# Loading and splitting layer 0's first weights by head group, another order of its first products, and more warming steps, in a four-layer graph kernel on eight cores

## The chip, the cores and the metric

The kernel runs on the eight cores of one Trainium2 chip. Each core takes one of the eight graphs of the batch and runs the same program; the cores don't talk to each other. The metric is the device time of the slowest core, in microseconds (us).

## The reference

Four graph attention layers follow one another on x of 1024 nodes by 256 features, with a dense 1024 x 1024 adjacency for each graph. The change touches the first one only:

```python
Q = (x @ W_q + b_q).reshape(B, N, H, hd)        # H = 8 heads of hd = 32
K = (x @ W_k + b_k).reshape(B, N, H, hd)
V = (x @ W_v + b_v).reshape(B, N, H, hd)
scores = einsum('bihd,bjhd->bhij', Q, K) / sqrt(hd)
soul_bias = (x @ w_g[:D])[:, :, None] + (x @ w_g[D:])[:, None, :] + b_g
scores = scores + (soul_bias + log(adjacency + 1e-9))[:, None, :, :]
out = einsum('bhij,bjhd->bihd', softmax(scores), V).reshape(B, N, D) + x
```

The later three are a single-head attention with a masked line, a transformer layer with a feed-forward part, and an attention with an output projection and a layer norm. Inputs and outputs are float32.

## The kernel before, in words

Every engine has its instructions written out by hand in one block, in the order in which it runs them, and waits on semaphores. SyncE (SP) issues nearly all DMAs, in order, so what stands behind a waiting DMA waits too.

**Precision.** A float32 matrix is split into two float16 parts: ScalarE copies it to float16 ("hi"), VectorE subtracts that from the whole ("lo"). A product is then three float16 multiplies for each of two 128-row chunks of the depth, six in all, each with 512 columns (`TERMS`, line 523).

**The prologue** is all that lies ahead of layer 0's first attention step, and what the change is about. Its inputs are x transposed (`x_cols`, in two halves of 512 nodes), the weights of q, k and v (`w_first`, 256 KB each), the bias vectors (`vec`), the first 128 adjacency rows (`ring_adj`) and some bias rows. Its products go through four PSUM banks in the order that `projections` and `dense_ring` write down. `BY_GROUP` names the q and k products as (head group, q or k, half of the nodes); the first six of them are made ahead of attention: q of group 0 for the first half, k of group 0 for the first and the second half, k of group 1, q of group 1, and k of group 1 for the second half. Between them stand two "soul" products, which make the rows of `soul_bias` for each half of the nodes. Each result is copied out by ScalarE (`act_take_qk`, line 567, and `take_soul`), its lo part is made by VectorE (`dve_split_qk`, line 648, and `split_soul`, line 1603), and SP stacks the parts into `q_cat` and `k_cat` with three DMAs for each product (`sp_stack`, line 469). GpSimd issues four small DMAs for the soul rows (`pool_soul_rows`, lines 495 and 496), after it has split v's weights (line 746).

Layer 0's first score product (line 949) waits for nine stacking DMAs of head group 0, for the four soul DMAs, and for the split of the sixth q/k product. `keep_warm` runs float32 multiplies of the identity whose result nobody reads (line 1083); one step gives two records in the trace. `k_offset` (line 1622) makes one constant for layer 1 out of the bias rows. `FIRST_V` pairs of v tiles are multiplied ahead of attention, and `FIRST_PIECES` says at which attention step the rest of v and other products are made.

**Attention** then runs 64 units (8 heads x 8 row tiles of 128). In a step VectorE adds the log adjacency to a unit's scores and takes the row minimum (line 1421), ScalarE makes the exponentials (line 1280), TensorE transposes a previous unit (line 958) and multiplies it by v. Step s of VectorE is: score pass of unit s, then the v tile or other piece of step s - 1, then the copies of turned units.

Of the kernel before, what the change touches and what calls it, by code (L numbers as in the profile page):

```python
# [15 lines left out]
P = 128  # L16
CORES, N, D = 8, 1024, 256
# [14 lines left out]
SCALE = float(HD) ** -0.5  # L32
# [10 lines left out]
ALU = mybir.AluOpType  # L43
ACT = mybir.ActivationFunctionType
# [75 lines left out]
           {6: 0, 14: 1, 22: 2, 30: 3, 38: 4, 46: 5}]  # L120

FIRST_V = 2
FIRST_PIECES = {0: ("V", 2), 1: ("V", 3), 7: ("Q", 0), 11: ("Q", 1), 15: ("kw", 0)}

def turned_owner(a, u):
# [36 lines left out]
FIRST_QK = 6  # L164
# [12 lines left out]
def projections(ring, layer):  # L177

    def x_half(h):
        for i in (2 * h, 2 * h + 1):  # L180
            ring.add((layer, "xT", i), "act" if layer == 2 else "lo", split=True)

    if layer:
        x_half(0)
    if layer == 3:
        ring.add(("ffn", "down", 3), "dve")
    for i in range(8 if layer else FIRST_QK):
        if layer and i == X_HALF_AT[layer]:
            x_half(1)
        ring.add((layer, "qk", i), "lo", split=True)  # L190
        if layer == 0 and i == 1:
            for h in range(2):
                ring.add(("soul", h), "lo", split=True)

def dense_ring():
# [63 lines left out]
def graph_layers(nc, t):  # L260
# [7 lines left out]
    def sem(name):  # L268
# [7 lines left out]
    w_qkv = [sb("w_qkv0", [P, 3, 2, DC, D], F16),  # L276
             qkv_bytes[:, :].bitcast(F16).rearrange("p (i s c n) -> p i s c n", i=3, s=2, c=DC)]
# [33 lines left out]
    soul = flat[:, 0:N].bitcast(F16).rearrange("p (s n) -> p s n", s=2)  # L311
# [281 lines left out]
    def act_take_qk(act, ring, a, pieces):  # L593

        for i in pieces:
            g, m, _ = QK[STACK[a]][i]
            act_split(act, ring, (STACK[a], "qk", i), qk_half(STACK[a], i, 0), ACT.Identity,
                      bias=col(f"bk{a}" if m else f"sbq{a}", g))
# [60 lines left out]
    with nc.allow_non_contiguous_dma(reason="packed vectors, once"), nc.Block() as block:  # L659
        @block.sync  # L660
        def _(sp):
            for c in range(DC):
                sp.dma_start(x_cols[:, 0, c], t["x_cols"][:, 0, c]).then_inc(x_cols_in[c], 16)
            for i in range(2):
                sp.dma_start(w_first[:, i], t["w_first"][:, i]).then_inc(w_first_in[i], 16)
            sp.dma_start(vec[:, 0:NCOLS_IN], t["cols"]).then_inc(cols_in, 16)
            sp.dma_start(x_cols[:, 1], t["x_cols"][:, 1]).then_inc(x_cols_in[DC], 16)
            sp.dma_start(w_first[:, 2], t["w_first"][:, 2]).then_inc(w_first_in[2], 16)
            sp_load_adj(sp, 0)
            sp.dma_start(first_rows, t["rows"][0:FIRST_ROWS].partition_broadcast(P)).then_inc(rows_in, 16)  # L670
            sp_stack(sp, 0, 0, 0, (0,))
            sp_stack(sp, 0, 1, 0, (0,))
            sp_stack(sp, 0, 1, 0, (1,))
            sp_load_adj(sp, 1)
            sp_stack(sp, 0, 0, 1, (0,))
            sp_stack(sp, 0, 1, 1, (0, 1))
            sp.dma_start(fc_rows[:, :, :], t["fc_rows"]).then_inc(fc_in, 16)
            sp_load_adj(sp, 2)

            def pair_done(a, q):  # L680

                sp.wait_ge(v_low, v_low_before[a] + 16 * (q + 1))
                for i in range(2):
                    sp_load_adj(sp, STACK[a] * NT + 2 * q + 4 + i)

            LATE_BEHIND = {4: (0,), 8: (1, 2), 12: (3, 4), 20: (5,), 28: (6, 7), 36: (8,), 44: (9, 10), 52: (11,)}
            for u in range(0, UNITS, 4):
                sp_turn_unit(sp, 0, u)
                if u == 0:
                    sp_load_adj(sp, 3)  # L690
                if u == 8:
                    for g in range(2):
                        sp_stack_late_q(sp, g)
                    sp.dma_start(x_sb[:, :, :], t["x_rows"]).then_inc(x_in, 16)
                for i in LATE_BEHIND.get(u, ()):
                    sp_load_late(sp, i)
                if u == 60:
                    sp.dma_start(rows[:, 0:2], t["rows"][LATER_ROWS:LATER_ROWS + 2].partition_broadcast(P)
                                 ).then_inc(rows_in, 16)
                if u % 16 == 12:  # L700
                    pair_done(0, u // 16)
            for q in range(PAIRS):
                sp.wait_ge(v_low, UNITS + 2 * (q + 1))
                for i in range(2):
                    sp_load_adj(sp, NT + 2 * q + 4 + i)
                if q == 0:
                    sp.dma_start(rows[:, 2:], t["rows"][LATER_ROWS + 2:].partition_broadcast(P)).then_inc(rows_in, 16)
            sp_stack_first(sp, 2)
            sp_stack_rest(sp, 2)
            for u in range(0, UNITS, 4):  # L710
                if by_dma(1, u):
                    sp_turn_unit(sp, 1, u)
                if u == 4:
                    sp.dma_start(w_o_both[:, :, :, :], t["w_o"]).then_inc(w_o_in, 16)
                if u % 16 == 12:
                    pair_done(1, u // 16)
            sp.wait_ge(pe_pv, pvs_before[1] + GROUPS)
            sp.wait_ge(pe_turn, turn.filled((1, "R", GROUPS - 1)))
            for i in range(LATE_ENDS["qkv1"], len(LATE)):
                sp_load_late(sp, i)  # L720
            sp_stack_first(sp, 3)
            sp_stack_rest(sp, 3)
            for u in range(0, UNITS, 4):
                sp_turn_unit(sp, 2, u)
                if u % 16 == 12 and u < 32:
                    pair_done(2, u // 16)
            for start, end in ((0, 4), (4, 6), (6, NT)):

                sp.wait_ge(v_normed, 2 * NT + end)
                sp.dma_start(t["out"][:, start:end], y_sb[:, start:end]).then_inc(y_out, 16)  # L730
            sp.wait_ge(y_out, 48)
            sp.wait_ge(w_o_in, 16)

        @block.gpsimd
        def _(pool):
# [6 lines left out]
            pool.wait_ge(p_ones, 1)  # L742
            pool.memset(k_cat[ROWS:ROWS + SOUL_ROWS, :, :].bitcast(F32), TWO_ONES).then_inc(p_ones, 1)
            pool.wait_ge(p_ones, 2)
            pool.wait_ge(first_hi, 7)
            pool.tensor_tensor(w_qkv[0][:, 2, 1], w_first[:, 2], w_qkv[0][:, 2, 0], ALU.subtract).then_inc(v_lo_w, 1)
            own_steps = 0

# [181 lines left out]
        def _(pe):  # L930
# [149 lines left out]
            def keep_warm(steps):  # L1080

                for _ in range(steps):
                    pe.matmul(bank_o[:, 0:P], ident[:, :], ident[:, :], start=True, stop=True)
# [21 lines left out]
            def layer0_qk(pieces):  # L1105

                for i in pieces:
                    g, m, h = QK[0][i]
                    pe.wait_ge(first_lo, {(0, 0): 3, (1, 0): 4, (1, 1): 6}[m, h])
                    pe_qk(pe, dense, 0, (i,))  # L1110

            def soul_product(h):
# [3 lines left out]
                           lambda s, c: xT_first[:, s, c, h * HALF:(h + 1) * HALF])  # L1116

            pe.wait_ge(id_ready, 1)
            keep_warm(10)
            layer0_qk((0, 1))  # L1120
            soul_product(0)
            pe.wait_ge(first_lo, 6)
            soul_product(1)
            layer0_qk((2, 3, 4, 5))
            pe.wait_ge(v_lo_w, 1)
            for i in range(FIRST_V):
                pe_v(pe, 0, i)
# [97 lines left out]
        def _(act):  # L1225
# [77 lines left out]
                act.activation(xT_first[:, 0, chunks, h * HALF:(h + 1) * HALF], x_cols[:, h, chunks], ACT.Copy  # L1303
                               ).then_inc(first_hi, 1)

            def first_w(i):

                act.wait_ge(w_first_in[i], 16)
                act.activation(w_qkv[0][:, i, 0], w_first[:, i], ACT.Copy, scale=1.0 if i else SCALE
                               ).then_inc(first_hi, 1)  # L1310

            for c in range(DC):
                first_x(0, slice(c, c + 1), c)
            first_w(0)
            first_w(1)
            act.wait_ge(consts, SBQ_DONE)
            act_take_qk(act, dense, 0, (0,))
            for c in range(DC):
                first_x(1, slice(c, c + 1), DC)
            act_take_qk(act, dense, 0, (1,))  # L1320
            first_w(2)

            def take_soul(h):

                act_split(act, dense, ("soul", h), soul[:, 0, h * HALF:(h + 1) * HALF], ACT.Identity, bias=col("soul"))

            take_soul(0)
            take_soul(1)
            act_take_qk(act, dense, 0, (2,))
            log(0)  # L1330
            act_take_qk(act, dense, 0, (3, 4, 5))
            log(1)
# [65 lines left out]
        def _(dve):  # L1398
# [238 lines left out]
            dve.memset(vec[:, COLS["minus_half"]:COLS["minus_half"] + NT], -0.5).then_inc(consts, 1)  # L1637
            for c in range(DC):
                first_x(0, slice(c, c + 1), c + 1)
            dve.wait_ge(first_hi, 3)  # L1640
            dve.scalar_tensor_tensor(out=w_qkv[0][:, 0, 1], in0=w_first[:, 0], scalar=SCALE, in1=w_qkv[0][:, 0, 0],
                                     op0=ALU.mult, op1=ALU.subtract).then_inc(first_lo, 1)
            dve.wait_ge(first_hi, 4)
            dve.tensor_tensor(w_qkv[0][:, 1, 1], w_first[:, 1], w_qkv[0][:, 1, 0], ALU.subtract).then_inc(first_lo, 1)
            dve.wait_ge(cols_in, 16)
            for a in range(3):
                dve.tensor_scalar(vec[:, COLS[f"sbq{a}"]:COLS[f"sbq{a}"] + DC],
# [9 lines left out]
            for c in range(DC):  # L1657
                first_x(1, slice(c, c + 1), 5 + c)
            dve_split_qk(dve, dense, 0, (1,))
            k_offset()  # L1660
            split_soul(0)
            split_soul(1)
            dve_split_qk(dve, dense, 0, range(2, FIRST_QK))

            attention(0, {6: spread_kw,
                          HALF_FREE: lambda: dve_split_xT(dve, dense, 1, 0)})
# [169 lines left out]
```

## Time and profile before

| | us |
|---|---|
| median of 3 runs | 560.55 (560.39 to 570.4) |
| profiled execution, its own time | 561.14 |
| its slowest core, core 1, first to last instruction | 559.3 |
| spans of the eight cores | 554.1 to 559.3 |
| TensorE busy on core 1 | 515.5 (92%) |
| VectorE busy on core 1 | 468.0 (84%) |
| ScalarE busy on core 1 | 424.6 (76%) |

The profiled execution's time is a little longer than its slowest core's span, as it holds what lies around the program. The busy shares are means over the whole program; the prologue, the first 26 us, is a small part of it. Instructions are told by line of the kernel and tile.
### The profile page before, as it was taken

How to read it: one execution, taken by the hardware profiler on the slowest of the kernel's cores; microseconds unless marked ns; L12 is line 12 of the kernel's file. 1: busy time of each engine (PE TensorE's matmuls, PEld its weight loads, DVE VectorE, ACT ScalarE, POOL GpSimd, SP SyncE). 2: the span in 40 equal slices, each digit the busy share in tenths (PEclk: the TensorE clock that was granted, in tenths of full speed). 3: DMA queues.
4: the chain of work that ended last, by engine and by line, in shares of the span. 5: the costliest groups of instructions: out<-in, count | busy, mean ns of one | idle time of the engine just before them, and what ended most of it. 6: DMA issues, size and time to landing. Idle time of an engine off the chain costs nothing.

```text
span 559.3 us, 11656 instructions; the slowest of 8 cores (554.1 to 559.3 us)
## 1 busy us (share of the span) xinstructions
PE 515.5 (92%) x4378; PEld 348.9 (62%) x4378; DVE 468.0 (84%) x886; ACT 424.6 (76%) x734; POOL 303.7 (54%) x215
## 2 busy tenths in 40 slices
PE   7888999999998798989999999889999799999994
PEld 4456666666777684656767666545866466667662
DVE  4798999999669997898989999585348999899976
ACT  4488999998635546799999998585437999999970
POOL 5255366767754405998475804657033466674431
PEclk8998999999998999999999999999999999999998
DMA  6694977585504421716050414400018573643421
GB/s 200 187 194 113 273 124 166 120 185 99 134 1 141 150 77 57 207 28 125 15 131 9 84 71 55 150 3 2 2 57 206 76 152 77 147 73 65 77 59 75
DMA packets 102806, 58.24 MB, mean 104 GB/s; under 512 B 86720, under 2 KB 93632, under 8 KB 102624
## 3 DMA queue, kind: packets, MB, share of 16 engines
q1 hardware_dynamic: 102624, 57.45, 43.8%
q8 instruction: 35, 0.57, 0.5%
q14 instruction: 19, 0.16, 0.1%
q0 software_dynamic: 128, 0.07, 0.1%
HBM read 25.97 MB, written 1.05 MB: 48 GB/s over the span
## 4 chain that ended last, share of the span: by engine, by line
PE 59%; DVE 18%; ACT 13%; issue 6%; DMA 2%; SPq 0%; POOL 0%; DVEq 0%; POOLq 0%; ACTq 0%
PE bank_tr L958 18%; PE bank_sc L523 10%; PE bank_sc L949 9%; PE bank_o L1034 9%; DVE probs L1421 7%; ACT probs L1280 5%; PE bank_o L965 5%; PE bank_sc L1163 2%; DVE pt L625 2%; ACT pt L1244 2%; PE bank_tr L1073 2%; DVE pt L1478 2%; DVE pt L634 1%; DVE probs L1681 1%; DMA pt<-in_w_first 1%
## 5 line engine op out<-in xcount | busy, mean ns | idle before, releaser
L1421 DVE CUSTOM_DVE_ANT_0 probs<-bank_sc,ring_adj 128x1024 f32<-128x1024 f32 x168 | 203.1, 1216 | 2.7 <-PE bank_sc L949 2.1
L1280 ACT ACTIVATE probs<-probs,low_units 128x1024 f32<-128x1024 f32 x168 | 192.5, 1146 | 16.5 <-DVE low_units L1421 14.0
L958 PE MATMUL bank_tr<-ident,probs 128*128 128x128 f32 x1248 | 171.0, 278 | 16.4 <-ACT pt L1244 5.8
L958 PEld LDWEIGHTS bank_tr<-ident,probs 128*128 128x128 f32 x1248 | 141.2, 142 | 62.7 <-issue 21.1
L1478 DVE COPY pt<-bank_tr 128x512 f32<-128x512 f32 x152 | 104.5, 687 | 22.2 <-PE bank_tr L958 19.8
L949 PE MATMUL bank_sc<-k_cat,q_cat 96*128 96x512 f16 (+1 forms) x384 | 112.5, 383 | 7.8 <-DVE low_units L1421 5.1
L1244 ACT ACTIVATE pt<-bank_tr 128x512 f32<-128x512 f32 x168 | 97.6, 588 | 16.6 <-PE bank_tr L958 16.0
L1034 PE MATMUL bank_o<-pt,v_sb 128*32 128x256 f32 x1216 | 100.4, 384 | 0.0
L965 PE MATMUL bank_o<-pt,v_parts 128*32 128x256 f16 x480 | 65.0, 274 | 1.7 <-ACT pt L1244 1.7
L965 PEld LDWEIGHTS bank_o<-pt,v_parts 128*32 128x32 f16 x480 | 40.7, 96 | 31.9 <-issue 27.7
L949 PEld LDWEIGHTS bank_sc<-k_cat,q_cat 96*128 96x128 f16 (+1 forms) x384 | 34.5, 98 | 27.8 <-DVE low_units L1421 9.9
L1034 PEld LDWEIGHTS bank_o<-pt,v_sb 128*32 128x32 f32 x1216 | 39.4, 109 | 10.1 <-issue 6.1
L817 POOL TENSOR_SCALAR staged<-probs 128x1024 f16<-128x1024 f32 x12 | 12.5, 1044 | 49.8 <-ACT probs L1280 49.8
L567 ACT ACTIVATE pt<-bank_sc,vec 128x512 f16<-128x512 f32 x24 | 16.5, 687 | 21.2 <-PE bank_sc L523 21.1
L1280 ACT ACTIVATION_READ_ACCUMULATOR probs<-probs,low_units 128x1 f32 x168 | 32.2, 191 | 0.0
L625 DVE TENSOR_TENSOR pt<-pt 128x512 f16<-128x512 f32 x24 | 22.6, 967 | 10.4 <-ACT pt L574 10.3
L854 POOL TENSOR_TENSOR x_sb<-x_sb,rows 128x512 f32<-128x512 f32 x12 | 15.8, 1347 | 27.7 <-PE bank_sc L509 23.0
L837 POOL TENSOR_TENSOR small<-small,vec 128x4 f32<-128x4 f32 (+3 forms) x8 | 7.3, 909 | 41.3 <-DVE small L1549 41.3
L1163 PE MATMUL bank_sc<-v_sb,pt 128*128 128x256 f32 x128 | 29.0, 379 | 0.0
L573 ACT ACTIVATE pt<-bank_sc,vec 128x512 f16<-128x512 f32 x24 | 17.5, 730 | 14.9 <-PE bank_sc L523 9.3
L806 POOL TENSOR_TENSOR ring_adj<-ring_adj,col_row 128x1024 f32<-128x1024 f32 x8 | 19.0, 2372 | 16.3 <-ACT col_row L1236 16.2
L817 POOL TENSOR_SCALAR staged<-spare 128x1024 f16<-128x1024 f32 x12 | 12.5, 1044 | 26.9 <-ACT spare L1280 26.9
(140 smaller groups left out, 828.9 us busy)
## 6 DMA issues: line engine op xcount, KB each, us to landing
ring_adj<-in_adj SPq DMA_DIRECT2D x32, 512.0 KB, 4.8
q_cat<-pt SPq DMA_DIRECT2D x30, 128.0 KB, 2.9
staged<-in_w_late SPq DMA_DIRECT2D x15, 256.0 KB, 3.8
k_cat<-pt SPq DMA_DIRECT2D x18, 128.0 KB, 2.3
k_cat<-pt SPq DMA_DIRECT2D x9, 256.0 KB, 4.0
x_sb<-in_x_rows SPq DMA_DIRECT2D x1, 1024.0 KB, 7.0
rows<-in_rows SPq DMA_DIRECT2D x1, 896.0 KB, 6.5
pt<-in_w_first SPq DMA_DIRECT2D x3, 256.0 KB, 6.2
```

The lines of the kernel that those rows point to most:

```text
L523: last = pe.matmul(out, lhs(l, c), rhs(r, c), start=(k == 0), stop=(k == len(steps) - 1))
L625: dve.tensor_tensor(lo, whole, hi, ALU.subtract).then_inc(v_lo, 1)
L817: pool.tensor_scalar(hi, whole, 1.0, 0.0, ALU.mult, ALU.add).then_inc(p_hi, 1)
L949: last = pe.matmul(bank_sc[:, 2 * (u % 2) + h2, :], q_cat[0:rows, h, tile * P:(tile + 1) * P], k_cat[0:rows, h, h2 * HALF:(h2 + 1) * HALF] ...
L958: last = pe.transpose(bank_tr[:, turn.bank((*key, i)), q * P:(q + 1) * P], src[:, (4 * i + q) * P:(4 * i + q + 1) * P], ident[:, :])
L965: return pe.matmul(bank_o[0:HD, :], v_parts[:, v_part, m, group % 2, :], pt_parts[:, group % 2, :, p_part, m, :].rearrange("p (n j) q -> p ...
L1034: last = pe.matmul(bank_o[32 * j:32 * j + 32, :], v_sb[:, m, h * HD:(h + 1) * HD], pt[:, group % 2, :, m, :].rearrange("p (n j) q -> p n j ...
L1163: last = pe.matmul(bank_sc[:, gat_bank(n), 0:D], gat_pt[:, n % 2, m, :], v_sb[:, m, :], start=(m == 0), stop=(m == NT - 1))
L1244: act.activation(dst, bank_tr[:, turn.bank(key), :], ACT.Copy).then_inc(turn_free["act"], 1)
L1280: act.activation(probs_slot(a, s), probs_slot(a, s), ACT.Exp, scale=-1.0, bias=lift_slot(s) if by_dma(a, s) else low_slot(s), accum_out=su ...
L1421: dve.tensor_tensor_reduce(probs_slot(a, u), bank_sc[:, 2 * (u % 2):2 * (u % 2) + 2, :], ring_adj[:, tile % 4, :], -1.0, BIG, ALU.add, ALU ...
L1478: dve.tensor_copy(dst, bank_tr[:, turn.bank(key), :].rearrange("p (m n) -> p m n", n=P)).then_inc(turn_free["dve"], 1)
```

## The change

- The weights of q and k are loaded in two other pieces: first the columns of head group 0 (0 to 128) of both, then, behind the bias vectors and x's second half, the columns of group 1. ScalarE's copies and VectorE's splits follow the same pieces, so there are four of each with 256 columns and not two with 512.
- k's second half of group 0 is multiplied, copied out and split between the two soul products and not after both. v's weights are copied to float16 after that product's copy-out.
- 26 warming steps in place of 10.
- `k_offset` moves from between the splits to behind the last of them.
- One pair of v tiles is made ahead of attention in place of two; the second one is made at step 0 and the later ones a step later.

```diff
-FIRST_V = 2
-FIRST_PIECES = {0: ("V", 2), 1: ("V", 3), 7: ("Q", 0), 11: ("Q", 1), 15: ("kw", 0)}
+FIRST_V = 1
+FIRST_PIECES = {0: ("V", 1), 1: ("V", 2), 2: ("V", 3), 7: ("Q", 0), 11: ("Q", 1), 15: ("kw", 0)}
...
-        if layer == 0 and i == 1:
-            for h in range(2):
-                ring.add(("soul", h), "lo", split=True)
+        if layer == 0 and i in (1, 2):
+            ring.add(("soul", i - 1), "lo", split=True)
...
-            for i in range(2):
-                sp.dma_start(w_first[:, i], t["w_first"][:, i]).then_inc(w_first_in[i], 16)
+            sp.dma_start(w_first[:, 0:2, :, 0:P], t["w_first"][:, 0:2, :, 0:P]).then_inc(w_first_in[0], 16)
             sp.dma_start(vec[:, 0:NCOLS_IN], t["cols"]).then_inc(cols_in, 16)
             sp.dma_start(x_cols[:, 1], t["x_cols"][:, 1]).then_inc(x_cols_in[DC], 16)
+            sp.dma_start(w_first[:, 0:2, :, P:D], t["w_first"][:, 0:2, :, P:D]).then_inc(w_first_in[1], 16)
...
-            pool.wait_ge(first_hi, 7)
+            pool.wait_ge(first_hi, 9)
...
-                    pe.wait_ge(first_lo, {(0, 0): 3, (1, 0): 4, (1, 1): 6}[m, h])
+                    pe.wait_ge(first_lo, 8 if g else {(0, 0): 3, (1, 0): 4, (1, 1): 6}[m, h])
...
-            keep_warm(10)
+            keep_warm(26)
             layer0_qk((0, 1))
             soul_product(0)
-            pe.wait_ge(first_lo, 6)
+            layer0_qk((2,))
             soul_product(1)
-            layer0_qk((2, 3, 4, 5))
+            layer0_qk((3, 4, 5))
...
-            first_w(0)
-            first_w(1)
+            for i in range(2):
+                first_w(i, 0, slice(0, P))
             act.wait_ge(consts, SBQ_DONE)
             act_take_qk(act, dense, 0, (0,))
             for c in range(DC):
                 first_x(1, slice(c, c + 1), DC)
             act_take_qk(act, dense, 0, (1,))
-            first_w(2)
+            for i in range(2):
+                first_w(i, 1, slice(P, D))
...
             take_soul(0)
+            act_take_qk(act, dense, 0, (2,))
+            first_w(2, 2, slice(0, D))
             take_soul(1)
-            act_take_qk(act, dense, 0, (2,))
...
+            first_w(slice(0, P), 3)
...
             dve_split_qk(dve, dense, 0, (1,))
+            first_w(slice(P, D), 7)
+            split_soul(0)
+            dve_split_qk(dve, dense, 0, (2,))
+            split_soul(1)
+            dve_split_qk(dve, dense, 0, range(3, FIRST_QK))
             k_offset()
-            split_soul(0)
-            split_soul(1)
-            dve_split_qk(dve, dense, 0, range(2, FIRST_QK))
```

The new `first_w` of VectorE splits the columns `n` of q's and then of k's weights, each behind ScalarE's copy of them.

## Rows read from the trace of the kernel before

**Rows 1.** Spans and mean granted TensorE clock of cores.

```profile
core 0: 554.1 us, clock 0.997
core 1: 559.3 us, clock 0.984
...
core 3: 556.6 us, clock 0.997
```

**Rows 2.** Timeline, core 1: start, duration, engine, line, operation, count, idle before.

```profile
1.53 4.53 PE L1083 MATMUL bank_o<-ident 128*128 128x128 f32 x20 [1.53 <-POOL ident L738]
...
7.97 0.69 DVE L1641 SCALAR_TENSOR_TENSOR w_qkv<-pt,w_qkv 128x512 f16<-128x512 f32 x1 [1.26 <-ACT w_qkv L1309]
...
8.72 4.45 PE L523 MATMUL bank_sc<-w_up,w_qkv 128*128 128x512 f16 x12 [2.66 <-DVE w_qkv L1641]
...
14.56 1.16 POOL L746 TENSOR_TENSOR w_qkv<-pt,w_qkv 128x512 f16<-128x512 f32 x1 [5.96 <-ACT w_qkv L1309]
14.60 1.41 DVE L1622 CUSTOM_DVE_ANT_0 pt<-pt 128x256 f32<-128x256 f32 x1
...
15.59 5.34 PE L523 MATMUL bank_sc<-w_up,w_qkv 128*128 128x512 f16 x24
...
16.29 1.41 DVE L1603 SCALAR_TENSOR_TENSOR pt<-bank_sc,vec,pt 128x512 f16<-128x512 f32 x2
17.09 0.69 ACT L567 ACTIVATE pt<-bank_sc,vec 128x512 f16<-128x512 f32 x1 [0.61 <-PE bank_sc L523]
...
17.81 0.75 DVE L648 SCALAR_TENSOR_TENSOR pt<-bank_sc,vec,pt 128x512 f16<-128x512 f32 x1
18.02 0.78 POOL L495 DMA_DIRECT2D k_cat<-pt  x1 [2.30 <-DVE pt L1603]
...
19.82 0.52 POOL L496 DMA_DIRECT2D q_cat<-pt  x1
...
26.07 1.23 DVE L1421 CUSTOM_DVE_ANT_0 probs<-bank_sc,ring_adj 128x1024 f32<-128x1024 f32 x1 [1.79 <-PE bank_sc L949]
...
32.98 1.22 DVE L1421 CUSTOM_DVE_ANT_0 w_qkv<-bank_sc,ring_adj 128x1024 f32<-128x1024 f32 x1
...
164.44 3.07 PE L1083 MATMUL bank_o<-ident 128*128 128x128 f32 x26
```

**Rows 3.** Chain of waits (start, duration, what): core 1, then core 0, then core 3.

```profile
19.82 5.56 DMA k_cat<-pt
...
23.58 1.22 DVE probs L1421
...
26.14 0.60 DVE v_sb L1488
...
29.62 1.14 DVE w_qkv L1421
...
26.06 1.22 DVE probs L1421
```

**Rows 4.** Core 1 by stretch: length, busy us (count) by engine, PEclk, DMA share, GB/s.

```profile
9.00:10.00 1.00, 1.00 (x5) 0.36 (x4) 0.97 (x6) 0.00 (x1) 0.00 (x0) 0.62 1.04 418
23.50:25.50 2.00, 0.13 (x2) 0.07 (x2) 0.69 (x1) 0.00 (x0) 0.00 (x0) 1.00 0.65 224
26.20:26.40 0.20, 0.20 (x3) 0.10 (x1) 0.20 (x1) 0.00 (x0) 0.00 (x0) 0.77 0.49 184
```

**Rows 5.** DMA issues in 19.7:20.4, median us to landing: core 1, then core 3.

```profile
k_cat<-pt SPq DMA_DIRECT2D x2, 128.0 KB, 4.4
...
q_cat<-pt POOLq DMA_DIRECT2D x1, 16.0 KB, 5.3
...
q_cat<-pt POOLq DMA_DIRECT2D x1, 16.0 KB, 3.0
```

**Rows 6.** Timeline of TensorE on core 6.

```profile
1.53 4.05 PE L1083 MATMUL bank_o<-ident 128*128 128x128 f32 x20 [1.53 <-POOL ident L738]
```

**Rows 7.** Core 2 by stretch.

```profile
13.00:14.00 1.00, 1.00 (x4) 0.34 (x3) 0.74 (x2) 0.44 (x1) 0.00 (x0) 1.00 0.08 30
```

More of the change, by code:

```diff
@@ L1304, in first_x, with first_w @@
                                ).then_inc(first_hi, 1)
-            def first_w(i):
-                act.wait_ge(w_first_in[i], 16)
-                act.activation(w_qkv[0][:, i, 0], w_first[:, i], ACT.Copy, scale=1.0 if i else SCALE
+            def first_w(i, piece, n):
+                act.wait_ge(w_first_in[piece], 16)
+                act.activation(w_qkv[0][:, i, 0, :, n], w_first[:, i, :, n], ACT.Copy, scale=1.0 if i else SCALE
                                ).then_inc(first_hi, 1)
@@ L1639, in _, with first_w @@
                 first_x(0, slice(c, c + 1), c + 1)
[L1640 to L1644, printed above, removed]
+            def first_w(n, hi_done):
+                hi, lo = ([w_qkv[0][:, i, part, :, n] for i in range(2)] for part in range(2))
+                dve.wait_ge(first_hi, hi_done)
+                dve.scalar_tensor_tensor(out=lo[0], in0=w_first[:, 0, :, n], scalar=SCALE, in1=hi[0],
+                                         op0=ALU.mult, op1=ALU.subtract).then_inc(first_lo, 1)
+                dve.wait_ge(first_hi, hi_done + 1)
+                dve.tensor_tensor(lo[1], w_first[:, 1, :, n], hi[1], ALU.subtract).then_inc(first_lo, 1)
+            first_w(slice(0, P), 3)
             dve.wait_ge(cols_in, 16)
```

## The prediction

> **What bounds the kernel now.** I read the spans of all cores first [rows 1], then the first 32 us of core 1 (the slowest), because every edit lies there. The metric is the slowest core, so the question is what makes one core slower than another. The chains of waits and the timeline give the start of the first score pass on VectorE (line 1421, unit 0): 23.58 on core 0, 26.06 on core 3, 26.07 on core 1 [rows 2, 3]. The spans are 554.1, 556.6 and 559.3 [rows 1]. The differences are 530.5, 530.5 and 533.2. So once unit 0 has started, two cores that started 2.5 us apart need the same 530.5: a microsecond won or lost in the prologue is one at the end. Core 1 has 2.7 us more behind its start, and the granted clock shows a part of that: after 1.87 us without a matmul in 23.5:25.5 it falls from 2.4 to 1.2 GHz near 26.3 [rows 4]. From unit 0 to unit 4 core 1 needs 32.98 - 26.07 = 6.91, core 0 29.62 - 23.58 = 6.04 [rows 2, 3]: that fall cost 0.87.
>
> **The prologue on core 1** [rows 2]. Ten warming steps (20 records) run from 1.53 for 4.53. TensorE then idles 2.66 until VectorE has split q's weights (7.97 + 0.69), and starts q at 8.72. The clock falls inside 9:10 [rows 4]: the first 12 multiplies of 512 columns take 4.45, where 24 later ones take 5.34 (0.22 each). k's second half is the fifth product, started at 15.59; it is copied out at 17.09 and split at 17.81 (0.75). Its three stacking DMAs follow; the last, from 19.82, lands 5.56 later [rows 3] and releases the scores. The soul rows are close behind. Their split ends at 17.70, GpSimd issues four DMAs from 18.02, the last at 19.82, which lands 5.3 later, at 25.1 [rows 2, 5]. So removing the first wait alone would uncover the second one 0.3 us earlier.
>
> **The change part by part**, on core 1, with T0 for the start of q's product.
>
> *Warming, 10 to 26 steps.* The first ten take 4.53. Thirteen later ones at the full clock take 3.07 with their drain [rows 2], about 0.215 each without it. If the clock rises where the ten steps ended, T0 = 1.53 + 4.53 + 16 x 0.215 = 9.5: TensorE starts 0.8 *later* than now, but at the full clock. Core 6 did its ten steps in 4.05 [rows 6], so 9.0 is the lower end. Core 2 still makes only four multiplies in 13:14 [rows 7], so it was at 1.2 GHz there, although the clock column reads 1.00. Each microsecond by which the rise comes later costs half a microsecond of T0. I take 9.5 for core 1, near 10 for cores like 2 and 3, 10.5 as upper end.
>
> *Weights by head group.* A split of 512 columns takes 0.69 on VectorE [rows 2]; one of 256 lies between half of that and all of it, say 0.4, and on ScalarE likewise. q and k of group 0 would be ready some 0.6 earlier than 8.67. That is worth nothing, because T0 is set by the warming steps. Four passes in place of two cost some 0.1 more each. The pieces come in packets of a quarter the size; a delay of up to 1.4 (8.1 against 9.5) stays hidden under the warming, beyond that it moves T0. On SP's queue the second piece now goes behind the vectors and x's second half, so those can only land sooner; no gain, since ScalarE turns to x only after q's copy-out.
>
> *k's second half ahead of the second soul product.* A copy-out starts 1.5 after its product (15.59 to 17.09) and takes 0.69 [rows 2]. q: out 11.0 to 11.7, split to 12.45. x's second half: two splits at 0.69 behind that, 13.8. k's second half: product 13.8 to 15.1, out 15.3 to 16.0, split to 16.75, against 18.56 now. Its third stacking DMA starts near 18.05. The landings of the last two stacking DMAs have a median of 4.4 on core 1, the last one's 5.56 is the worst [rows 3, 5]: landed by 23.6 at the latest, against 25.38. That wait goes; it held back 1.8 or more.
>
> *What is late next: the soul rows.* The second soul product runs 15.1 to 16.4. ScalarE has v's weights (0.6, an estimate from the copy-out's 0.69) ahead of its copy-out: 16.6 to 17.3; the split (0.7) ends at 18.05, against 17.70 now. GpSimd's split of v's weights (1.16) moves from 14.56 to 16.6 and ends at 17.8, just in time. So the four DMAs start at 18.4, the last at 20.2. The last one's landings are 5.3 on core 1 and 3.0 on core 3 [rows 5]. SP's 512 KB adjacency load, now issued behind the last soul row (after 19.82), will be issued near 18.7, ahead of it. I take 3.9, between the two: 24.1, ends 23.2 and 25.5.
>
> Of so small a transfer the Trainium skill (DMA: Bandwidth & Descriptors, Anatomy of one DMA) says that it costs about 2.0 us plus its bytes over 436 GB/s; by that the rows would be there at 22.2. No soul row here was that quick, so the sum doesn't use it.
>
> *VectorE's own queue.* `k_offset` leaves its gap at 14.60 and goes behind the last split; it holds VectorE for 16.29 - 14.60 = 1.69 [rows 2]. The last product ends at 20.3, its copy-out at 21.2, its split at 21.95; with 1.69 and the first v tile (0.69, as other passes of that size) that is 24.3. Unit 0 cannot start sooner, however soon the rows land.
>
> *V's second piece moved into the loop.* It ran while VectorE waited for the scores. Inside the loop VectorE goes pass behind pass, and a v tile takes 0.60 of the chain (core 0 at 26.14) [rows 3]. Cost 0.6, on the path. TensorE's 12 multiplies of 256 columns for it lie beside VectorE's 1.2 us passes.
>
> *The sum on core 1.* Unit 0 follows the last landing by 0.69 (19.82 + 5.56 = 25.38, and 26.07). Rows at 24.1 plus 0.69: 24.8 against 26.07, -1.3. V in the loop: +0.6. Net -0.7. With a landing of 3.0 VectorE's 24.3 decides: -1.2. With 5.3: unit 0 at 26.2, +0.7. T0 at its ends: -0.5, +1.0. TensorE will idle from about 21.7 to 24.1, 2.4 against 1.87, so I leave core 1's fall of the clock where it is. Core 3 with T0 = 10: 26.06 becomes 25.3, plus 0.6, -0.2. Core 0 had the earliest start and loses: 23.58 becomes 25.3, plus 0.6, +2.3, a span of 556.4, still not the slowest. The change makes the cores alike more than it makes the slowest one faster.
>
> The profiled execution took 561.14, 1.8 more than its slowest span; the sum against it is 560.4. The median of the runs is 560.55, so -0.7 gives 559.9. As some cores gain nothing and one of them can be the slowest, I say **560.0**.
>
> **The rivals.**
> *A: the soul rows land quickly and the clock doesn't fall again.* For: 3.0 on core 3, whose mean clock of 0.997 has no fall in it [rows 1, 5]. Against: the large load is now ahead of the rows. It gives -1.2 from VectorE's limit and -0.9 without the fall: 558.5. Chance 0.2. The skill's 2.0 us is on this side.
> *B, slower: late soul rows take the place of k's, and the longer idle stretch before the scores drops the clock on more cores.* Core 1's clock fell after 1.87 without work. From a landing of 4.6, or T0 of 10.2, the gain is gone; a landing of 5.3 is +0.7, T0 at 10 adds 0.5, and a fall on a core that had none adds 0.9: with 0.7 to 2.1 in all, 561.2 to 562.6. Chance 0.3.
> *C: the change doesn't do what it says, the clock stays at 1.2 GHz through all 26 steps.* T0 = 1.53 + 26 x 0.453 = 13.3, 3.8 later: 563.8. Against: on core 1 the clock had risen by 9, since only a raised clock can fall [rows 4]. Chance 0.05.
>
> **How the numbers follow.** Forecast 0.45, A 0.2, B 0.3, C 0.05. The range leaves out C, the last of A and the end of B: 558.2 to 562.3. A change of under 2% (11 us) is about what a measurement of this kernel can tell from none; no case reaches it. So 0.01 faster, 0.97 same, 0.02 slower.
>
> **What would show it.** Right: no gap between the warming steps and q; q's product at 9 to 10.5, at 0.22 a multiply; the first scores waiting for a soul row or unit 0 for VectorE's last split, and no longer for k's stacking; `k_offset` at 22 to 24, just before v and unit 0; unit 0 at 24.5 to 26 on all cores; spans closer together. Wrong: unit 0 before 24 on core 1, k's stacking still the last to land, or a span that differs from unit 0's start plus 531 by more than 1.5 us on most cores.

## The result, and the profile after

The kernel after took 562.75 us in the median of 20 runs (561.4 to 568.38); the kernel before took 561.3 in 20 runs of its own. The ratio is 1.0034, interval 1.0019 to 1.0049: slower by 0.34%, some 1.9 us, where 560.0 with a range up to 562.3 was forecast. The sign and the size are those of rival B. The ratio leaves out executions in which a whole die ran slow, the two medians (1.45 apart) do not.

The spans of the eight cores in the profiled execution after, with the mean granted clock:

```profile
core 0: 558.3 us, clock 0.990
core 1: 558.2 us, clock 0.990
core 2: 558.8 us, clock 0.989
core 3: 560.8 us, clock 0.987
core 4: 556.4 us, clock 0.990
core 5: 562.2 us, clock 0.985
core 6: 558.0 us, clock 0.992
core 7: 558.3 us, clock 0.994
```

Against [rows 1]: core 0 gave up 4.2, core 3 as much, and core 1, for which the forecast's sum was made, won 1.1. The other five gave up 0.8 to 6.6. No core reads 0.997 any more.

The timeline of the slowest core, core 5 (start, duration, engine, line, operation, idle before), shows that the prologue up to the soul rows went as worked out:

```profile
1.53 8.05 PE L1082 MATMUL bank_o<-ident 128*128 128x128 f32 x52 [1.53 <-POOL ident L737]
...
9.41 2.75 PE L522 MATMUL bank_sc<-w_up,w_qkv 128*128 128x512 f16 x12
...
15.93 0.75 DVE L647 SCALAR_TENSOR_TENSOR pt<-bank_sc,vec,pt 128x512 f16<-128x512 f32 x1 [0.30 <-ACT pt L566]
16.57 1.16 POOL L745 TENSOR_TENSOR w_qkv<-pt,w_qkv 128x512 f16<-128x512 f32 x1 [7.97 <-ACT w_qkv L1308]
...
17.23 0.75 DVE L1604 SCALAR_TENSOR_TENSOR pt<-bank_sc,vec,pt 128x512 f16<-128x512 f32 x1 [0.55 <-ACT pt L566]
...
18.29 0.78 POOL L494 DMA_DIRECT2D k_cat<-pt  x1 [0.56 <-DVE pt L1604]
...
19.76 0.58 SPq L440 DMA_DIRECT2D ring_adj<-in_adj  x1
...
20.10 0.52 POOL L495 DMA_DIRECT2D q_cat<-pt  x1
...
21.78 0.42 DVE L1623 CUSTOM_DVE_ANT_0 pt<-pt 128x256 f32<-128x256 f32 x1
...
26.45 1.15 ACT L1231 ACTIVATE ring_adj<-ring_adj,vec 128x1024 f32<-128x1024 f32 x1 [5.37 <-DMA ring_adj<-in_adj]
...
27.83 1.22 DVE L1422 CUSTOM_DVE_ANT_0 probs<-bank_sc,ring_adj 128x1024 f32<-128x1024 f32 x1 [4.65 <-PE bank_sc L948]
```

No gap is left between the warming steps and q's product (9.41, forecast 9.5), twelve multiplies take 2.75 and not 4.45 [rows 2], and k's second half is split from 15.93 and not from 17.81. The last soul row is issued at 20.1 (forecast 20.2). Then nothing follows from it for 6.59 us. The chain of waits of core 5, and after it that of core 4, the quickest core:

```profile
20.10 6.59 DMA q_cat<-pt
26.69 0.09 issue
26.78 1.86 PE bank_sc L948 x4
28.64 2.56 PE bank_tr L522 x12
...
19.99 3.98 DMA q_cat<-pt
23.97 0.09 issue
24.06 0.61 PE bank_sc L948 x2
24.67 0.02 issue
24.69 1.23 DVE probs L1422
```

On all eight cores the scores wait for this q row and no longer for k's stacking. Its landings are 3.98, 4.91, 4.99, 5.10, 5.23, 5.55, 5.79 and 6.59, median 5.17; the forecast used 3.9, with 5.3 as the upper end. In the kernel before the same row landed in 3.01 to 5.33, median 3.85. Unit 0 starts at 24.69 to 27.83, median 26.24; before it was 23.58 to 26.07, median 24.94. That is +1.3. From unit 0 to the end the median core needs 532.4, where it needed 530.9: another +1.5.

TensorE by stretch on core 5, then on core 1 (length, busy us and count by engine, then granted clock, DMA share, GB/s), answers to [rows 4]:

```profile
21.60:26.60 5.00, 0.06 (x1) 0.00 (x0) 1.51 (x5) 0.15 (x1) 0.00 (x0) 0.96 0.98 219
28.00:29.00 1.00, 1.00 (x5) 0.57 (x4) 1.00 (x2) 0.00 (x0) 0.00 (x0) 0.50 1.09 207
...
22.00:25.00 3.00, 0.11 (x1) 0.13 (x2) 1.15 (x4) 0.00 (x0) 0.00 (x0) 0.81 1.03 273
25.00:28.00 3.00, 3.00 (x13) 1.69 (x12) 2.36 (x4) 2.08 (x2) 0.00 (x0) 0.56 1.07 227
```

TensorE is idle for nearly five microseconds in 21.6:26.6 and then works at 1.2 GHz. In 25:34 the clock fell to 0.5 on seven cores, before on core 1 alone; only core 4, with the shortest wait, was spared. Its wait of 2.51 was still longer than the 1.87 after which core 1's clock fell before, so the length of the wait alone doesn't tell. The DMA share of 0.98 beside an idle TensorE says where to look: while the row is awaited, the DMA engines are busy with something else. In the timeline above the second adjacency load goes out at 19.76, and ScalarE's pass behind its landing starts at 26.45; the soul row, issued 0.3 after the load, lands at 26.69. On seven of the eight cores the row and the load land within 0.75 of each other; on core 4 the row is 2.4 ahead.

### The profile page after: what moved, and what is told of

Same layout as the page of the kernel before. It is cut to its first block, busy times and chain, and to the rows that moved or that the text cites. A ratio compares the mean times of both kernels' runs of the same rounds, so it can differ in the third digit from the quotient of the medians.

```text
span 562.2 us, 11722 instructions; the slowest of 8 cores (556.4 to 562.2 us)
## 1 busy us (share of the span) xinstructions
PE 518.3 (92%) x4410; PEld 352.6 (63%) x4410; DVE 466.4 (83%) x888; ACT 425.9 (76%) x736; POOL 303.4 (54%) x215
## 4 chain that ended last, share of the span: by engine, by line
PE 60%; DVE 18%; ACT 12%; issue 6%; DMA 1%; POOL 1%; DVEq 0%; POOLq 0%; ACTq 0%
PE bank_tr L957 18%; PE bank_sc L522 10%; PE bank_sc L948 9%; PE bank_o L1033 9%; DVE probs L1422 6%; ACT probs L1279 5%; PE bank_o L964 5%; PE bank_sc L1162 2%; DVE pt L624 2%; ACT pt L1243 2%; PE bank_tr L1072 2%; DVE pt L1479 2%; PE bank_o L1082 1%; DVE probs L1690 1%; DMA q_cat<-pt 1%
## 5 line engine op out<-in xcount | busy, mean ns | idle before, releaser
L1279 ACT ACTIVATE probs<-probs,low_units 128x1024 f32<-128x1024 f32 x168 | 193.0, 1149 | 19.7 <-DVE low_units L1422 15.2
L957 PEld LDWEIGHTS bank_tr<-ident,probs 128*128 128x128 f32 x1248 | 141.3, 142 | 61.8 <-issue 21.2
L566 ACT ACTIVATE pt<-bank_sc,vec 128x512 f16<-128x512 f32 x24 | 16.5, 689 | 20.8 <-PE bank_sc L522 20.7
L624 DVE TENSOR_TENSOR pt<-pt 128x512 f16<-128x512 f32 x24 | 22.6, 966 | 10.4 <-ACT pt L573 10.3
```

Source lines behind the costliest of these rows:

```text
L624: dve.tensor_tensor(lo, whole, hi, ALU.subtract).then_inc(v_lo, 1)
L957: last = pe.transpose(bank_tr[:, turn.bank((*key, i)), q * P:(q + 1) * P], src[:, (4 * i + q) * P:(4 * i + q + 1) * P], ident[:, :])
L1279: act.activation(probs_slot(a, s), probs_slot(a, s), ACT.Exp, scale=-1.0, bias=lift_slot(s) if by_dma(a, s) else low_slot(s), accum_out=su ...
```

## The experiments

Theory S: the last soul row lands late because the second adjacency load (512 KB) is issued at nearly the same time; all else follows. Rivals: the longer warming and its clock (W), v's place in the loop, small GpSimd transfers that are slow by themselves (P). Each ratio is to the kernel before on the same chip, with its 95% interval. "Unit 0" and "behind" (unit 0 to the end) are medians of the eight cores of the profiled execution.

| kernel | ratio | interval | unit 0 | behind |
|---|---|---|---|---|
| before | 1 | | 24.94 | 530.9 |
| after | 1.0034 | 1.0019 to 1.0049 | 26.24 | 532.4 |
| after, adjacency load early | 0.9978 | 0.9957 to 0.9999 | 23.85 | 531.4 |
| after, soul product first, v's weights late | 1.0069 | 1.0051 to 1.0086 | 28.1 | 532.7 |
| after, 10 warming steps | 1.0036 | 1.0021 to 1.0051 | 25.6 | 532.2 |
| after, idle stretch filled | 1.0018 | 1.0000 to 1.0036 | 26.2 | 532.2 |
| before, adjacency load early | 0.9984 | 0.9966 to 1.0001 | 24.1 | 531.3 |
| after, soul product and v's weights first | 0.9991 | 0.9974 to 1.0009 | 23.4 | 532.8 |
| after, two pairs of v first | 1.0025 | 1.0010 to 1.0041 | 27.3 | 532.1 |
| after, load early and two pairs of v | 0.9975 | 0.9955 to 0.9995 | 24.4 | 531.4 |
| before, 26 warming steps | 0.9991 | 0.9978 to 1.0005 | 23.8 | 532.4 |
| after, load early, 10 warming steps | 0.9987 | 0.9972 to 1.0001 | 23.8 | 532.0 |
| after, two loads | 1.0064 | 1.0048 to 1.0081 | 27.3 | 532.5 |
| after, load early, soul rows on SyncE | 0.9997 | 0.9980 to 1.0013 | 25.0 | 530.4 |

**The adjacency load early.**

```diff
             sp.dma_start(first_rows, ...).then_inc(rows_in, 16)
+            sp_load_adj(sp, 1)
             ...
             sp_stack(sp, 0, 1, 0, (1,))
-            sp_load_adj(sp, 1)
```

> The kernel after, with the second adjacency load (512 KB) issued right behind the first bias rows instead of ahead of the soul rows' landing. Theory S (the soul rows land late, 5.0 to 6.6 us after their issue, because that load is ahead of them): the last soul row lands in 2.5 to 4, unit 0 starts at 24.3 to 25, 1.5 to 2 us sooner than in the kernel after (24.7 to 27.8), ratio to before 0.998 to 1.000. Rival W (the extra warming steps and the clock that falls later are the cause): unit 0 may come sooner but the clock still falls behind it, ratio 1.001 to 1.003. Rival P (GpSimd's small transfers are slow by themselves, whatever stands in the queue): landing stays at 5 to 6, ratio 1.003.

Its chain of waits on core 1:

```profile
20.20 2.46 DMA q_cat<-pt
22.66 0.09 issue
22.75 0.61 PE bank_sc L948 x2
23.35 0.02 issue
23.38 1.22 DVE probs L1422
```

The row lands in 2.44 to 2.46 on six cores (3.8 and 4.4 on the other two), unit 0 starts at 23.2 to 25.0, and the loss turns into a small gain, whose interval ends just under 1. P falls: the same small transfers, issued in the same way, are quick. W falls too, since all 26 steps are still there. The clock stays up in 22:34 on seven cores. The load isn't free at its new place: it takes 8.8 to 11.5 there, where it took 4.9 to 6.7, and the first six stacking DMAs take up to 4.2, where they took 2.2 to 2.5. Nothing waits for any of them yet.

**Two loads in its place.**

```diff
             sp_load_adj(sp, 1)
+            sp_load_adj(sp, 2)
             ...
             sp.dma_start(fc_rows[:, :, :], t["fc_rows"]).then_inc(fc_in, 16)
-            sp_load_adj(sp, 2)
```

> The kernel after with two adjacency loads (1 MB) issued where it has one, ahead of the soul rows' last DMA. If the load ahead is what stretches that landing (2.45 with none, 4.0 to 6.6 with one), it is 6.5 to 8 with two and the clock falls on all cores: ratio 1.006 to 1.010. If the stretch comes from something else, the ratio stays at 1.0035.

Core 5:

```profile
20.73 8.37 DMA q_cat<-pt
```

The landings are 4.39 to 8.37 and the loss nearly doubles. On core 0, whose landing was 4.39, the clock did not fall behind the wait, where I had expected a fall on all cores. With none, one and two loads beside it, the median landing is 2.46, 5.17 and 5.7, the ratio 0.9978, 1.0034 and 1.0064. The rise of the median landing from one to two is smaller than I expected (6.5 to 8); the ratio is as expected. The longest landing rises from 6.59 to 8.37, and the latest unit 0 from 27.83 to 30.23.

**Ten warming steps.**

```diff
-            keep_warm(26)
+            keep_warm(10)
```

> The kernel after, with 10 warming steps in place of 26. Theory S: q starts at 7.5 to 8.5 at the lower clock on most cores; the second soul split ends at about the same time as with 26 steps (both near 18), so the ratio stays at 1.002 to 1.004. Rival W: ratio falls to 1.000 or below, and the level of 0.81 in the granted clock of one die goes away.

The ratio is that of the kernel after: warming is not the cause. Its landings are 4.1 to 5.8, and the clock falls behind the wait all the same. q starts at 7.4 to 8.7.

**26 warming steps alone, and ten with the load early.**

> The kernel before with 26 warming steps in place of 10 and nothing else. q then starts at 9 to 10.4 and not at 7.5 to 9.1, at the full clock. If warming is worth nothing by itself (the kernel after lost nothing when it went back to 10), unit 0 stays within 0.5 of before on the late cores and gets later on the early ones: ratio 0.999 to 1.001. If the longer warming is the harm, 1.002 or more; if it is a help hidden by the late soul rows, 0.998.

> The kernel after with the second adjacency load early (ratio 0.9978 with 26 steps), now with 10 warming steps. With the soul rows out of the way the chain from q's start sets unit 0. If warming helps there, the slow clock of q's and k's first products makes it later again: ratio 0.999 or more. If it doesn't, 0.9975 to 0.998.

Both as expected for a step worth little: 0.9991 alone, and 0.9987 against 0.9978 with the load early. The intervals overlap, so a gain of up to a tenth of a percent from the warming is neither shown nor excluded. The first of the two has something else to teach. Unit 0 starts 1.2 sooner than before in the median, but "behind" grows by 1.5. Its chain on core 1:

```profile
20.80 7.02 DMA ring_adj<-in_adj
27.82 0.02 issue
27.84 1.15 ACT ring_adj L1232
28.99 2.28 ACT probs L1280 x4
```

ScalarE takes the logarithm of the second adjacency tile ahead of attention, in its order of instructions. With the load issued at 20.8 and landed at 27.8, the exponentials of units 0 and 1 wait until 28.99. So this load bounds the start by itself as soon as the scores come sooner; my sum knew only VectorE's limit. In the kernel after it costs next to nothing: only on core 4 did the exponentials wait for it, and that core needed 0.1 more than others without a fall of the clock up to unit 8.

**The second soul product first**, twice: with v's weights copied behind k's second half, and with them copied ahead of both soul rows.

```diff
...
-            layer0_qk((2,))
+            pe.wait_ge(first_lo, 6)
             soul_product(1)
-            layer0_qk((3, 4, 5))
+            layer0_qk((2, 3, 4, 5))
...
+            first_w(2, 2, slice(0, D))       # only in the second of the two
             take_soul(0)
-            act_take_qk(act, dense, 0, (2,))
-            first_w(2, 2, slice(0, D))
             take_soul(1)
+            act_take_qk(act, dense, 0, (2,))
+            first_w(2, 2, slice(0, D))       # only in the first
```

> The kernel after, with the second soul product, its copy-out and its split ahead of k's second half again (only the order of the products undone). Theory S: the soul rows are issued some 1.5 us sooner and ahead of the adjacency load, and land by 22; k's stacking becomes the last at 23.5 to 25, as before; ratio 1.000 to 1.002. Rival W: the order plays no part, ratio stays at 1.003.

> As the second experiment (second soul product ahead of k's second half), but v's weights are copied by ScalarE ahead of the soul rows' copy-outs, as in the kernel before, so that GpSimd's split of them doesn't hold back the soul DMAs. Theory S: the soul DMAs start at 16.5 to 17.5, ahead of the adjacency load, and land in 2.5 to 4; k's third stacking DMA is the last to land; ratio 1.000 to 1.002. If the soul rows are still the last, at 5 us or more, the place of the adjacency load is not the cause.

The first missed its expectation by far, and by my own edit. GpSimd splits v's weights ahead of the soul DMAs, and ScalarE's copy of them now came behind both soul rows and k's second half. GpSimd on core 3:

```profile
18.18 1.16 POOL L746 TENSOR_TENSOR w_qkv<-pt,w_qkv 128x512 f16<-128x512 f32 x1 [9.58 <-ACT w_qkv L1309]
19.28 0.78 POOL L495 DMA_DIRECT2D k_cat<-pt  x1
...
21.09 0.52 POOL L496 DMA_DIRECT2D q_cat<-pt  x1
```

The last of these rows landed 5.9 to 6.4 after its issue. With v's weights first the DMAs start at 16.4 to 17.9, the scores wait for k's stacking again, unit 0 comes at 22.6 to 24.0, and the loss is gone. The gain isn't larger because the adjacency load (19.3 to 21.2) is on the chain, as above: 19.27 with 6.55 on core 7.

**The idle stretch filled.**

```diff
                 pe_v(pe, 0, i)
+            keep_warm(14)
```

> The kernel after, with 14 more warming steps between the first v product and the first scores (3 us at the full clock, in TensorE's idle stretch). It leaves the landing of the soul rows alone. If the clock's fall behind unit 0 costs 0.9 on most cores, the granted clock stays up from 25 to 30 and the ratio falls from 1.003 to 1.0015 or below. If the falls cost nothing (VectorE sets the pace there), it stays at 1.003.

Core 1, the same stretches as shown for the kernel after:

```profile
22.00:25.00 3.00, 3.00 (x26) 2.64 (x25) 0.88 (x3) 1.15 (x1) 0.00 (x0) 1.00 1.06 233
25.00:28.00 3.00, 3.00 (x26) 2.39 (x25) 2.96 (x6) 1.56 (x3) 0.22 (x1) 1.00 1.06 221
```

The fall is gone from 22:34 on all cores, unit 0 is where it was, and the ratio goes from 1.0034 to 1.0018, with intervals that overlap. The price of the fall shows in the time from unit 0 to unit 5, the sixth score pass. Here are both passes on core 1, of the kernel after and then of this one:

```profile
25.61 1.23 DVE L1422 CUSTOM_DVE_ANT_0 probs<-bank_sc,ring_adj 128x1024 f32<-128x1024 f32 x1 [2.39 <-PE bank_sc L948]
35.75 1.22 DVE L1422 CUSTOM_DVE_ANT_0 probs<-bank_sc,ring_adj 128x1024 f32<-128x1024 f32 x1
...
24.99 1.22 DVE L1422 CUSTOM_DVE_ANT_0 probs<-bank_sc,ring_adj 128x1024 f32<-128x1024 f32 x1 [2.08 <-PE bank_sc L948]
33.48 1.22 DVE L1422 CUSTOM_DVE_ANT_0 probs<-bank_sc,ring_adj 128x1024 f32<-128x1024 f32 x1
```

That is 10.14 against 8.49. In the kernel after it is 9.19 to 10.38 on the seven cores with the fall and 8.49 on core 4; here it is 8.49 on all eight. So the fall costs 0.7 to 1.9 behind unit 0 on the seven, and up to 0.4 ahead of it: from the row's landing to unit 0 core 5 needs 1.14, core 4 needs 0.72. "Behind" shrinks by only 0.2 all the same, as seven cores now show a fall in 40:50 where two did after. From unit 0 to the last of the 64 units the cores need 117.2 in the median here, where cores without any fall need 116.5 (seven cores of the last kernel of the table). The fill moved the fall more than it removed it.

**Two pairs of v tiles first**, alone and with the load early (`FIRST_V = 2` and the pieces of before).

> The kernel after with two pairs of v tiles ahead of attention, as before. From unit 0 to the end it should need 0.6 less (one VectorE pass of 0.6 leaves the loop), and TensorE's idle stretch ahead of the scores shrinks by 1.3, so the clock should fall on fewer cores: 0.6 to 1.5 us faster than the kernel after, ratio 1.001 to 1.0025. If v's place costs nothing, 1.0035.

> The kernel after with both: the second adjacency load early (unit 0 at 23.2 to 24.2, as in the first experiment) and two pairs of v tiles ahead of attention (0.6 less behind unit 0, if VectorE has the time for it). Ratio 0.9965 to 0.998, the fastest so far. If the v tile now stands in VectorE's way ahead of unit 0 (its last split, k_offset and v tiles are all there at 22 to 23.5), no gain over 0.9978.

The ratios don't tell v's price: 1.0025 against 1.0034, 0.9975 against 0.9978. The first ratio is in its range, but not for the reason that I gave: the rows landed in 4.9 to 6.6, unit 0 came 1.0 later, and the clock fell on all eight cores and not on fewer. The traces do tell v's price, on cores whose clock doesn't fall there: unit 5 of the kernel before on core 0 (its unit 0 is at 23.58 [rows 3]); units 0 and 5 with the load early and two pairs, core 1; unit 5 with the load early and one pair, core 1 (its unit 0 is at 23.38, above):

```profile
31.47 1.22 DVE L1421 CUSTOM_DVE_ANT_0 probs<-bank_sc,ring_adj 128x1024 f32<-128x1024 f32 x1
...
24.47 1.22 DVE L1422 CUSTOM_DVE_ANT_0 probs<-bank_sc,ring_adj 128x1024 f32<-128x1024 f32 x1
32.37 1.21 DVE L1422 CUSTOM_DVE_ANT_0 probs<-bank_sc,ring_adj 128x1024 f32<-128x1024 f32 x1
...
31.87 1.21 DVE L1422 CUSTOM_DVE_ANT_0 probs<-bank_sc,ring_adj 128x1024 f32<-128x1024 f32 x1
```

With two pairs it is 7.89 and 7.90, with one pair 8.49: 0.60, as forecast. Half of that is given back by unit 8 (13.63 against 13.95), and from unit 0 to the last of the 64 units it is 116.2 against 116.5. So v's place costs 0.3 in the end. The second kernel has another late landing, on core 4, where the early adjacency load had landed only at 19.68:

```profile
17.60 6.83 DMA k_cat<-pt
```

**The load early in the kernel before.**

> The kernel before with one edit: the second adjacency load is issued behind the first bias rows and not behind k's second stacking. If that load is what stretches the last landings in the prologue (4.2 to 5.6 for k's third stacking DMA, 3.0 to 5.3 for the last soul row), k's stacking lands in 2.3 to 3 and unit 0 starts 1.5 to 2.5 us sooner: ratio 0.996 to 0.998. Then what the first experiment gained belongs to the load's place. If the ratio stays at 0.999 to 1.001, the new order of the change is needed for the gain.

Unit 0 came 0.9 sooner, less than the 1.5 to 2.5 expected: k's third stacking DMA still took 3.8 to 4.1 on the cores where it was last. With its interval up to 1.0001 it is no clear gain, and 0.9984 and 0.9978 can't be told apart. What the change itself is worth beside a well placed load is below what these runs resolve.

**The soul rows on SyncE**, in the kernel after with the load early.

```diff
+            sp_load_adj(sp, 1)
             ...
             sp_stack(sp, 0, 1, 0, (1,))
-            sp_load_adj(sp, 1)
+            pool_soul_rows(sp)
...
-            pool_soul_rows(pool)
```

> The kernel after with the second adjacency load early and the four soul DMAs issued on SyncE's queue, behind k's second stacking, and not by GpSimd. With GpSimd they start 0.3 after the split and land in 2.45. On SyncE: start within 0.1, landing 2.2 to 2.4, but group 1's stacking queues behind them. Unit 0 0.2 to 0.4 sooner, ratio 0.997 to 0.998. If the queue's order hurts (SyncE still busy with k's stacking), 0.998 to 0.999.

Missed. They land in 2.2 to 2.5, but the last one starts at 20.6 to 22.8, since four more issues stand in a queue that is still busy with k's stacking. "Behind" is the lowest of all, 530.4, so part of the later start is given back. No core's clock falls in 40:50 here, where five do in the kernel after with the load early.

Two kernels have intervals that end under 1: the kernel after with the load early (559.7 us, 0.9978), and the same with two pairs of v first (560.41, 0.9975). Their intervals overlap almost wholly, so neither is shown to be the better.

## Why the prediction was wrong

Its steps in order:

- **The constant behind unit 0** held in kind: what delays unit 0 delays the end. But it was read from a kernel where the load never bound the start, and in other kernels it is 530.4 to 532.8.
- **Warming**: right. T0 was 9.1 to 10.3 on the eight cores (9.0 to 10.5 forecast), worth little.
- **Weights by head group**: right; the waits between them stayed hidden.
- **k's second half**: right. It was split by 16.7, and k's stacking is no longer last on any core.
- **The soul rows: this step failed, in the size of one term.** I took a landing of 3.9 with 5.3 as the end; it was 5.17 in the median and 6.59 on the slowest core. The 3.9 fits what these rows took in the kernel before (median 3.85), where the load was issued behind them [rows 2]. I had written that the load would be issued "ahead of it" and still took a value between two landings measured with the load *behind* the row. By my own sum 5.17 in place of 3.9 turns -0.7 into +0.6. The load even went out later than I said (19.76 on core 5, not 18.7: three issues of k's stacking took 3.0 on SyncE), 0.3 ahead of the last soul row. The experiments with none and two loads settle the cause. Of the Trainium skill's sentence on small transfers (DMA: Bandwidth & Descriptors, Anatomy of one DMA): with the load away the last row took 2.46 against its 2.0, and with the load beside it 3.98 to 6.59, so the measurement decides.
- **VectorE's own queue**: mis-sized and harmless. `k_offset` took 0.42 + 0.21 and not 1.69, as the last section tells; it never decided.
- **V in the loop**: 0.6 up to unit 5, as forecast, but 0.3 by the end of layer 0.
- **The clock's fall: this step failed too.** I left it on core 1 only and gave its spread to rival B. It spread to seven cores and cost them 0.7 to 1.9 behind unit 0. My price of 0.87 was a little low as well: unit 4 of core 0 starts at 29.54, where I read 29.62 from the chain, and up to unit 5 core 1 of the kernel before lost 0.94. Of the 1.5 by which "behind" grew in the median, v's place is 0.3, and the fall makes most of the rest.
- **The slowest core**: "makes the cores alike" missed. The landing's spread of 2.6 us among cores became 3.1 at unit 0 and 5.8 in the spans. The sum was made for core 1, and there it nearly held: its span is 1.1 shorter, where 0.7 was forecast. But core 1 had the longest landings of the eight and the only fall of the clock near unit 0, so it had something to win that the others had not.

Rival B was the right story, in both of its parts, and had 0.3. Its sum is +0.7 to +2.1, and the ratio gives +1.9; its 561.2 to 562.6 ends just under the 562.75 measured, as it starts from a lower median of the kernel before (560.55, and 561.3 beside the kernel after).

Open: why the same transfer lands in 3.98 on one core and 6.59 on another with the same order; why the clock falls on one core and not on another after waits of like length; and what stretches k's stacking to 4 to 6.8, and two soul rows to 3.8 and 4.4, with the load early.

## What to carry to other kernels

When a change takes the last wait away, the next one in line decides, so cost *its* transfer with what will share the DMA engines at its new time, and take the upper end when a large load moves beside it. A prefetch that nobody needs yet belongs where nothing waits for what it delays, not at the place where the loop happens to ask for it: the early load took longer itself and slowed others, and the kernel still gained. When an experiment reorders work, list for each engine everything that stands ahead of the critical issue: one misplaced copy of 0.6 us on ScalarE made GpSimd start the soul rows' DMAs 1.7 us later in the median (19.0 against 17.3), and the ratio was 1.0069 in place of 0.9991.

## What the runs showed of the hardware

**A VectorE pass with two SBUF inputs stands still beside a GpSimd pass.** `k_offset` multiplies two rows that both lie in SBUF. On core 1 of the kernel before it took 1.41, started together with GpSimd's split of 1.16 [rows 2]. Where it started 0.28 behind the split (core 5) it took 1.16, and where it started 0.92 behind (core 0) 0.51: on each of the eight cores it ends 0.27 to 0.29 after GpSimd's pass does. In the kernel after it took 0.42 at 21.78, with GpSimd idle. In the kernel before with 26 warming steps, core 7's GpSimd split began 13.61 and lasted 1.16, and this row starts behind it:

```profile
14.84 0.43 DVE L1622 CUSTOM_DVE_ANT_0 pt<-pt 128x256 f32<-128x256 f32 x1 [1.00 <-DMA pt<-in_rows]
```

The Trainium skill (SBUF — State Buffer, SBUF: two separate sides) says that the two engines share one pair of ports as an exclusive lock for a whole instruction, for a VectorE operation with two SBUF inputs against a GpSimd operation that reads SBUF. The rows agree: where the two overlap, `k_offset` never ends before GpSimd's pass.

**A third level of the granted clock.** In the profiled execution after, cores 0 to 3 read 0.81 from 18 or 19 to 33 or 34, apart from the fall to 0.5; cores 4 to 7 didn't. No other profiled execution here had it. It cost these cores time: from unit 0 to unit 5 they needed 10.00 to 10.15, where cores 6 and 7, whose fall to 0.5 was as long, needed 9.44 and 9.19. (Core 5's fall was twice as long, and it needed 10.38.) The level isn't the cause of the loss: the slowest core is on the other die, and the kernel after with ten warming steps has the same ratio with no 0.81 in its profiled execution. How often the level comes in other executions isn't known. The Trainium skill (TensorE: Matmul & The Clock Gate, Seeing it yourself) names a peak-current limiter that takes a whole die to 13/16, which is 0.81. The rows agree: all four cores of one die, and none of the other.
